# Full-height bias rows, one wait for the decoder's scan, and whole steps in the encoder's second half

## What was changed

Three parts. The tile of bias rows, `bpart`, gets 128 partitions instead of 3: it is cleared once, its first three rows are filled as before, and each matmul with it contracts over 128 rows. The decoder's scan waits for one semaphore, which both the tanh of ScalarE and the forget product of VectorE raise, instead of one for each. In the encoder's second half a step is done for f and b together: ScalarE does f's four gates, three of b's, f's tanh of the cell, b's output gate, b's tanh; VectorE does forget and scan of f, then of b, then the hidden products and the low part of f, then of b; TensorE does both recurrences and then both seeds.

```diff
-        bpart = sb("bpart", [PARTS, NB * P], BF16)
+        bpart = sb("bpart", [P, NB * P], BF16)
...
+            nc.gpsimd.memset(bpart[:], 0.0).then_inc(s_clear, 1)
...
-            a.activation(go[d][:], z[:, 2 * B:3 * B], ACT.Sigmoid, scale=1 / S).then_inc(ao_, 1)
+            if ao_ is not None:
+                act_out(d, s, ao_)
+
+        def act_out(d, s, ao_):
+
+            k = place(d, s)
+            z = z_igo[d][s // SEED][:, k * 3 * B:(k + 1) * 3 * B]
+            nc.scalar.activation(go[d][:], z[:, 2 * B:3 * B], ACT.Sigmoid, scale=1 / S).then_inc(ao_, 1)
...
+            def pair_apart(i):
+
+                for s in range(STEPS):
+                    n = i + s + 1
+                    act_step(0, s, zi[0], zf[0], af[0], ai[0], ao[0], n)
+                    act_step(1, s, zi[1], zf[1], af[1], ai[1], None, n)
+                    act_cell(0, cs[0], at[0], dc[0], n)
+                    act_out(1, s, ao[1])
+                    act_cell(1, cs[1], at[1], dc[1], n)
...
-            pair(T // 2 - STEPS, False, False, (False, False), prep=True)
-            with act.Fori(T // 2, T - STEPS, STEPS) as i:
-                pair(i, False, False, (False, False))
-            pair(T - STEPS, False, False, (False, False), last=True)
+            pair(T // 2 - STEPS, False, False, (False, False), prep=True, last=True)
+            with act.Fori(T // 2, T, STEPS) as i:
+                pair_apart(i)
...
-                        act_step(0, s, dzi, dzf, daf, dai, dao, i * STEPS + s + 1)
+                        act_step(0, s, dzi, dzf, daf, dready, dao, i * STEPS + s + 1)
...
-            mm(z, bpart[:, (4 * d + r) * H:(4 * d + r + 1) * H], ones[0:PARTS, 0:SEED * B], start=r in (0, 3))
+            mm(z, bpart[:, (4 * d + r) * H:(4 * d + r + 1) * H], ones[:, 0:SEED * B], start=r in (0, 3))
...
+            def pair_apart(i):
+
+                for s in range(STEPS):
+                    n = i * STEPS + s + 1
+                    half = s // SEED
+                    r = s % SEED
+                    recur(0, UF, s, zi[0], zf[0], dhi[0], dlo[0], n)
+                    recur(1, UB, s, zi[1], zf[1], dhi[1], dlo[1], n)
+                    for d, col in enumerate((i * P + (P + (half + 1) * SEED * B), (NCH - i) * P - half * SEED * B)):
+                        if r == 3:
+                            pe.wait_ge(af[d], n)
+                        seed_input(d, r, 1 - half, col)
+
...
+            pe.wait_ge(ao[1], T // 2 + 1)
+            seed_input(1, 3, 0, NCH // 2 * P + SEED * B)
             with pe.Fori(NCH // 2, NCH) as i:
-                pair(i, False, (False, False), (False, False))
+                pair_apart(i)
...
-                            mm(pA[:, 0:D], ones[0:PARTS, :], bpart[:, BO_COL:BO_COL + D], start=True)
+                            mm(pA[:, 0:D], ones[:], bpart[:, BO_COL:BO_COL + D], start=True)
...
-                            mm(pD[:, 0:NE * D], ones[0:PARTS, :], bpart[:, E3_COL:E3_COL + NE * D], start=True)
+                            mm(pD[:, 0:NE * D], ones[:], bpart[:, E3_COL:E3_COL + NE * D], start=True)
...
-                dve.wait_ge(dp_, n)
-                dve.wait_ge(ai_, n)
+                if ai_ is None:
+                    dve.wait_ge(dp_, n * 2)
+                else:
+                    dve.wait_ge(dp_, n)
+                    dve.wait_ge(ai_, n)
...
+            def pair_apart(i):
+
+                for s in range(STEPS):
+                    n = i + s + 1
+                    for d in range(2):
+                        forget(d, cs[d][:], af[d], dp[d], n)
+                        cell(d, cs[d][:], dp[d], ai[d], dc[d], n)
+                    for d in range(2):
+                        hidden(d, s, at[d], dhi[d], dh[d], n)
+                        low(d, s, dh[d], dlo[d], n + d)
...
-                        forget(0, c_dec, daf, ddp, n)
-                        cell(0, c_dec, ddp, dai, ddc, n)
+                        forget(0, c_dec, daf, dready, n)
+                        cell(0, c_dec, dready, None, ddc, n)
```

More of the change, by code:

```diff
@@ L163, in tower @@
         s_identb = sem("s_identb")
+        s_clear = sem("s_clear")
         s_prep = sem("s_prep")
@@ L204, in tower @@
         daf = sem("daf")
-        dzi, dzf, dai, dao, dat = sem("dzi"), sem("dzf"), sem("dai"), sem("dao"), sem("dat")
-        ddp, ddc, ddhi, ddh, ddlo = sem("ddp"), sem("ddc"), sem("ddhi"), sem("ddh"), sem("ddlo")
+        dzi, dzf, dready, dao, dat = sem("dzi"), sem("dzf"), sem("dready"), sem("dao"), sem("dat")
+        ddc, ddhi, ddh, ddlo = sem("ddc"), sem("ddhi"), sem("ddh"), sem("ddlo")
         f_proj = sem("f_proj")
@@ L439, in _ @@
                     act.wait_ge(s_row, 1)
+                    act.wait_ge(s_clear, 1)
                     for k in range(3):
-                        nc.scalar.activation(bpart[:, k * 4 * P:(k + 1) * 4 * P], b_rows[k][0:PARTS, :], ACT.Copy).then_inc(s_bpart, 1)
+                        nc.scalar.activation(bpart[0:PARTS, k * 4 * P:(k + 1) * 4 * P], b_rows[k][0:PARTS, :], ACT.Copy).then_inc(s_bpart, 1)
                     for k in (UF, UB, WF, WB):
@@ L900, in _ @@
                 pair(i, FULL, FULL)
-            tail = [FULL, (False, True, (True, True)), (False, False, (True, False)), NONE + (True,), NONE]
+            tail = [FULL, (False, True, (True, True)), (False, False, (True, False)), NONE + (True,), None]
             for k in range(4):
                 pair(T // 2 - (4 - k) * STEPS, tail[k], tail[k + 1])
-            with dve.Fori(T // 2, T - STEPS, STEPS) as i:
-                pair(i, NONE, NONE)
-            pair(T - STEPS, NONE, None)
+            low(1, STEPS - 1, dh[1], dlo[1], T // 2 + 1)
+            with dve.Fori(T // 2, T, STEPS) as i:
+                pair_apart(i)
             dve.wait_ge(e_h1, SEED * NCH)
             dve.wait_ge(s_const, 17)
-            low(1, STEPS - 1, dh[1], dlo[1], T + 1)
             dve.wait_ge(s_zc, 1)
```

## The program it belongs to

```
h = einsum('btkh,ohk->bto', emb[clip(x[..., None] + offsets)], W) + b
def step(carry, xw):                       # one LSTM step
    h, c = carry
    z = xw + h @ U
    i, f, g, o = split(z, 4)
    c = sigmoid(f) * c + sigmoid(i) * tanh(g)
    h = sigmoid(o) * tanh(c)
xn = layernorm(h)
latent = concat([lstm(xn @ Wf + bf, Uf), lstm(xn @ Wb + bb, Ub, reverse)])
dec = lstm(broadcast(latent) @ Wd + bd, Ud, all steps)
h = h + dec @ Wo + bo
ff = layernorm(h)
rl = softmax(relu(ff @ router_w1 + b1) @ router_w2 + b2)
tw, ti = top_k(rl, 2);  rw = softmax(tw)
e = relu(relu(ff @ expert_w1 + b1) @ expert_w2 + b2) @ expert_w3 + b3     # 6 experts
h = h + sum(e[ti] * rw)
```

## The kernel as it stood

| what | value |
|---|---|
| time, median of 3 runs | 1910.31 us (1910.23 to 1910.49) |
| profiled execution: time / span | 1909.55 us / 1907.6 us |
| TensorE matmul busy | 1740.3 us (91%) |
| VectorE busy | 1413.7 us (74%) |
| ScalarE busy | 1106.9 us (58%) |
| granted TensorE clock in every stretch looked at | 1.00 |
| last bias seed of the encoder | starts at 993.8 us |
| one step of both directions, first half (f's bias seed 300.46 to the next 302.42) | 1.96 us |
| one step of both directions, second half (gate f of f 700.06 to the next 701.84) | 1.78 us |
| steps of the decoder (gate f at 1301.60, 1303.28, 1305.08, 1307.16) | 1.68, 1.80, 2.08 us |
| chain of waits, 300 to 302 us | TensorE lines only |
| chain of waits, 700 to 702 us | ScalarE and VectorE lines, issue 10.6% |

### Profiler output for the unedited kernel

How to read it: one execution, slowest core, us unless ns; L and a number is a source line. 1 busy time by engine, 2 the same in 40 slices (tenths; PEclk the granted TensorE clock), 3 DMA queues, 4 the chain that set the end, 5 groups by cost and what they waited for, 6 DMA issues and landing times.

```text
span 1907.6 us, 78486 instructions
## 1 busy us (share of the span) xinstructions
PE 1740.3 (91%) x25213; PEld 1403.5 (74%) x25213; DVE 1413.7 (74%) x9964; ACT 1106.9 (58%) x8726; POOL 255.0 (13%) x340
## 2 busy tenths in 40 slices
PE   5999999999999999999997888888888888888887
PEld 4888888888877777777775666666666666666665
DVE  5888888888876666666666777777777777777776
ACT  4777777777766655665554444444444444444443
POOL 3222222222000000000001111111111111111111
DMA  3111111111000000000000000000000000000000
GB/s 107 38 37 37 37 37 37 37 37 37 9 2 0 0 0 0 0 0 0 0 1 2 3 2 2 3 2 3 2 3 2 2 3 2 3 2 2 3 2 4
DMA packets 17738, 23.82 MB, mean 12 GB/s; under 512 B 12709, under 2 KB 12710, under 8 KB 17702
## 3 DMA queue, kind: packets, MB, share of 16 engines
q0 software_dynamic: 5120, 18.88, 3.5%
q1 hardware_dynamic: 12582, 4.50, 1.0%
HBM read 21.27 MB, written 2.10 MB: 12 GB/s over the span
## 4 chain that ended last, share of the span: by engine, by line
PE 34%; issue 28%; DVE 22%; ACT 8%; POOL 7%; DMA 0%; POOLq 0%; DVEq 0%; ACTq 0%
PE z_igo_b L502 10%; PE z_igo_f L502 9%; POOL ex L347 6%; ACT tcf L371 4%; DVE hhif L852 4%; PE pA L573 3%; DVE csb L847 3%; DVE csf L847 3%; ACT tcb L371 3%; PE z_f_f L502 3%; PE pB L502 3%; DVE h32b L854 2%; PE z_f_b L502 2%; DVE gfcf L841 2%; POOL rstd L345 2%
## 5 line engine op out<-in xcount | busy, mean ns | idle before, releaser
L502 PEld LDWEIGHTS z_igo_f<-hhif,hi 128*128 128x128 f16 x3072 | 242.8, 108 | 171.6 <-DVE hhif L852 135.3
L363 ACT ACTIVATE gff<-z_f_f 128x16 f32<-128x16 f32 x1024 | 187.2, 183 | 310.3 <-PE z_f_f L502 300.5
L502 PE MATMUL z_igo_f<-hhif,hi 128*128 128x16 f16 x3072 | 315.2, 183 | 50.2 <-DVE hhif L852 40.1
L502 PE MATMUL z_igo_f<-hhif,lo 128*128 128x16 f16 x3072 | 287.9, 174 | 0.0
L852 DVE SCALAR_TENSOR_TENSOR hhif<-gof,tcf 128x16 f16<-128x16 f32 x1024 | 178.5, 174 | 125.7 <-ACT tcf L371 98.1
L502 PEld LDWEIGHTS z_igo_f<-hhif,lo 128*128 128x128 f16 x3072 | 237.5, 111 | 9.4
L502 PE MATMUL z_igo_f<-hlof,hi 128*128 128x16 f16 x3072 | 233.5, 174 | 0.0
L841 DVE TENSOR_TENSOR gfcf<-gff,z_f_b 128x16 f32<-128x16 f32 x512 | 88.1, 172 | 160.2 <-ACT gff L363 153.6
L367 ACT ACTIVATE gof<-z_igo_f 128x16 f32<-128x16 f32 x1024 | 194.6, 190 | 0.0
L859 DVE TENSOR_TENSOR hlof<-h32f,hhif 128x16 f16<-128x16 f32 x1024 | 178.9, 175 | 17.4
L502 PE MATMUL z_f_f<-hlof,hi 128*128 128x16 f16 x1024 | 191.4, 187 | 0.0
(11 more groups left out here) (209 smaller groups left out, 6217.3 us busy)
## 6 DMA issues: line engine op xcount, KB each, us to landing
out_h<-yout SPq DMA_DIRECT2D x64, 32.0 KB
rows<-in_table,idx_c POOLq DMA_INDIRECT x62, 3.5
raw<-in_L_attn_Wd SPq DMA_DIRECT2D x2, 256.0 KB
raw<-in_L_attn_Uf SPq DMA_DIRECT2D x1, 256.0 KB, 2.9
raw<-in_L_attn_Ub SPq DMA_DIRECT2D x1, 256.0 KB, 4.1
raw<-in_L_attn_Wf SPq DMA_DIRECT2D x2, 128.0 KB, 5.1
raw<-in_L_attn_Wb SPq DMA_DIRECT2D x2, 128.0 KB, 5.4
raw<-in_L_attn_Ud SPq DMA_DIRECT2D x1, 256.0 KB
```

The source lines that it names most:

```text
L363: a.activation(gf[d][:], z_f[d][:, k * B:(k + 1) * B], ACT.Sigmoid, scale=1 / S).then_inc(af_, 1)
L502: return nc.tensor.matmul(o, l, r, start=start, stop=True, skip_group_check=True)
```

## Expected

The prediction took TensorE to bound the encoder's first half and latency its second, with TensorE also delaying each decoder chunk's first step. Gains of 33, 13, 13 and 19 us summed to 78 off 1910; forecast 1834 us, between 1803 and 1868.

## Timing with the edit

Change in run time: -4.4%.

The kernel takes 1825.58 us (median of 4 runs, 1825.21 to 1825.94) against 1910.39 us (1910.23 to 1910.49): a ratio of 0.9556, with an interval of 0.954 to 0.9573. That is 84.8 us less, 4.4%; the forecast was 1834 us, between 1803 and 1868.

What follows compares the result with a forecast made beforehand.

Steps and rivals of the forecast that it cites:

- the encoder's first half: Full-height bias saves about 0.3 us of TensorE a step, partly counting: 1.82 us instead of 1.96, 33 us in 232 steps.
- the first step of each decoder chunk: Decoder: hidden product's matmul waits behind two bias matmuls and what follows; without their gaps 0.3 us less, 64 chunks, 19 us.
- the same stalls cost nothing: Encoder's second half: bound by latency, not by TensorE; no bias gain was counted there.
- The order: Encoder's second half: f's path free up to b's scan, about 1.72 us a step; 0.05 us for 256 steps, 13 us.
- The feared outcome: Encoder's second half: directions run one behind the other, 2.1 us a step, 83 us lost, 1943 us total; chance of slower 0.04.
- The single wait: Decoder: scan on one wait instead of two, 0.03 us less in 512 steps, 13 us at most.
- the sum of 78 us: Whole kernel: gains of 33 us (first half), 13 us (order), 13 us (wait) and 19 us (decoder chunks), off 1910.

## Afterwards

### Why the prediction was right

**The main cause.** The bias rows at full height bring 61.4 us of the 85: with them alone the kernel takes 1849.4 us. In these traces a matmul that contracts over 3 or 64 rows between neighbours of 128 stalls TensorE on both sides. Before, the three-row bias matmul was followed by the next one after 0.16 us, although matmuls of the same 64 columns otherwise stand 0.05 us apart; after, 0.03 us follow it. With 64 rows in place of 128 the stall is back (0.17 us) and the changed kernel takes 1893.7 us, so it is the change of the number of rows that costs, not how few they are. The Trainium skill states in "TensorEngine Tiling (Array Packing)", under Key Properties, that changing the tiling mode drains TensorE. The traces fit it, if a matmul of 3 or 64 rows runs in another mode than one of 128: between matmuls of 64 columns a change of rows puts 0.16 to 0.18 us from start to start, in place of 0.05.

**Where the stall counted, step by step.** The prediction was that it counts where TensorE sets the pace. In the encoder's first half it forecast some 0.3 us less TensorE work a step, of which only part would count, since the latency of the recurrence takes over: 1.82 us a step instead of 1.96, 33 us in 232 steps. That is what happened. TensorE is free 0.42 us sooner in each step, the step fell by 0.158 us to a mean of 1.816 us, and the chain of waits now runs through VectorE and ScalarE. The new step was forecast to 0.01 us. That it is longer than the 1.775 us of the old second half comes, by the chain, from the embeddings' work on VectorE and, in a chunk's first step, from the turn of VectorE's loop; the prediction worked out no size for this part, so the exact hit is partly luck. The stage gained 38.9 us, 6 more than forecast, for two other reasons: the old step of 1.96 us was read off one step, while the mean was 1.974 (3 us more), and some 2 us were gained outside the 232 steps. At the first step of each decoder chunk the forecast was 0.3 us for 64 chunks, 19 us. With the bias alone this step goes from 2.07 to 1.69 us on the mean, since the hidden product's matmul no longer waits behind the experts' matmuls (it starts 0.05 us after the product in the changed kernel, instead of 0.50), and the decoder takes 22.6 us less. In the encoder's second half the same stalls cost nothing, as forecast: the bias alone leaves it at 1.78 us a step, since TensorE waits there anyway.

**The order.** The forecast was 1.72 us a step instead of 1.775, 13 us, by adding up the durations of f's path with b's scan ahead of f's hidden products. It was 1.715 us, and 15.0 us by the traces; with the new order of the encoder's second half alone the kernel takes 1894.1 us. The feared outcome, the two directions running one behind the other at 2.1 us a step, did not come: f's hidden products wait for b's scan but not for its tanh, b's gates run while f's scan does, and b's products while f's matmuls do.

**The single wait, the term most mis-sized.** The step of the prediction was "0.03 us less in 512 steps: 13 us at most". Times 512 this is 15.4 us, not 13, and a bound was put whole into the sum. With the scan put back on two semaphores the kernel takes 1832.6 us, so the wait is worth 7.0 us (5.8 us by the decoder's stage in the traces). That 0.03 of the 0.06 us between forget product and scan would go was not worked out from any row; the scan starts 0.021 us sooner. In three of a chunk's eight steps this does not reach the next gate, because TensorE or ScalarE still has other work in front.

So the sum of 78 us against 85 measured is one term too large by 6 us and three too small by 6, 2 and 4 us, with about 1 us outside the stages. Part of its nearness is luck: the 6 us too many for the wait make up for half of what the others lack. The forecast of 1834 us is also 2 us above what the sum gives (1910 less 78 is 1832).

### What to carry to other kernels

Look at the space around a small matmul, not at its duration: a bias row of three partitions took as long as its full-height form, but made TensorE stop before and after it, and zero rows up to the neighbours' height cost nothing that the times here show. Such a stall is worth removing only where the chain of waits runs through the engine that stalls; the same stalls in a stage bound by latency were free. Where two recurrences share the engines, add up one direction's path with just those operations of the other that stand ahead of it in the queue: that sum gave the new step to 0.01 us. And take the length of a step as a mean over whole chunks: the steps of one chunk differ by up to 0.15 us in the changed kernel, and a saving on one engine is lost in those steps where another has work in front.

### What the runs showed of the hardware

The granted clock in the records did not tell the kernels' speeds apart. The kernel before took 1910.23 us in an execution that lists 1.00 and 1910.84 us in one that lists a mean of 0.505. In the profile before, the windows list 1.00 in every stretch looked at; after, the profile has a mean clock of 0.506, and these rows at its start (same columns as the windows above):

```profile
18.00:20.00 2.00, 0.80 (x12) 0.41 (x8) 0.75 (x3) 1.77 (x5) 1.44 (x5) 1.00 0.14 29
20.00:22.00 2.00, 0.21 (x2) 0.24 (x3) 1.17 (x4) 2.00 (x5) 0.10 (x2) 0.56 0.83 210
22.00:24.00 2.00, 0.94 (x10) 0.57 (x9) 0.74 (x5) 1.18 (x5) 0.72 (x2) 0.50 0.11 17
```

The matmuls themselves say more. Timeline of TensorE after, the convolution's matmuls of 64 columns at the start of the run:

```profile
17.94 0.19 PE L521 MATMUL pB<-cw_hi,rT_hi 128*128 128x64 f16 x1
17.97 0.19 PE L521 MATMUL pB<-cw_lo,rT_hi 128*128 128x64 f16 x1
18.00 0.19 PE L521 MATMUL pB<-cw_hi,rT_lo 128*128 128x64 f16 x1
```

And the same matmuls before:

```profile
17.53 0.24 PE L502 MATMUL pB<-cw_hi,rT_hi 128*128 128x64 f16 x1
17.59 0.24 PE L502 MATMUL pB<-cw_lo,rT_hi 128*128 128x64 f16 x1
17.64 0.24 PE L502 MATMUL pB<-cw_hi,rT_lo 128*128 128x64 f16 x1
```

After, they stand 0.03 us apart, the spacing of the higher level, 2.4 GHz; before, 0.05 us, that of the lower, 1.2 GHz, in a row that lists 1.00. After, the clock fell between 20 and 22 us, when TensorE had been busy 0.80 us of the 2 us from 18 us on and 0.21 us of the 2 us from 20 us on, and stayed at 0.50; from there the convolution's matmuls of 64 columns stand 0.053 us apart (median), as they do before, and the half-precision matmuls of 16 and 64 columns over 128 rows last about the same in both (0.17 to 0.24 us). So both kernels ran practically the whole time at the lower level, and a listed 1.00 without any change of clock recorded did not mean the higher one. The Trainium skill warns in "TensorE: Matmul & The Clock Gate", under Seeing it yourself, that the clock's trace events have been seen to be unreliable; here the spacing of equal matmuls decides.
